# Dense experts with a Sinkhorn route: the route's iterations in a rhythm of seven steps, separate PSUM banks for gate and up, column maximum by TensorE and VectorE

### What does this kernel compute?

```python
def sinkhorn(cost, n_iters=20, epsilon=0.05):
    la = cost / epsilon
    for _ in range(n_iters):
        la = la - logsumexp(la, axis=-1, keepdims=True)     # over the 8 experts
        la = la - logsumexp(la, axis=-2, keepdims=True)     # over all 4096 tokens
    return jnp.exp(la)
...
pi = sinkhorn(-(xf @ gate_W.T))
_, top_idx = jax.lax.top_k(pi, 2)
g = jnp.einsum('nd,efd->enf', xf, W_gate)                   # 8 experts, f = 512
u = jnp.einsum('nd,efd->enf', xf, W_up)
y = jnp.einsum('enf,edf->end', silu(g) * u, W_down)
for k in range(2):
    out = out + y[top_idx[:, k], n_ar] * pi[:, k:k + 1]
```

### Which lines change?

The 19 iterations no longer stand one per step. They are in four rhythms of seven steps: five steps with an iteration (four in the last), and two without, in the second of which the logarithms of the span are subtracted. TensorE computes the total over partitions two or three steps behind in its own order, at the places that a table names. Gate has two PSUM banks, released by the silu, and up has three, released by the product; before, three pairs were released by the product. ScalarE waits for the gate alone. There are three silu and five product buffers, and the down projection lags four steps. The down projection has the product as its stationary operand, in four tiles of 128 tokens, so its result comes with tokens on the partitions and the transposes are dropped; it alternates between two banks. All additions to the residual come after steps 30 and 31 (two after 30, five after 31, the last after the final down projection, from PSUM). The guarded column maximum is computed by a TensorE transpose, a VectorE maximum and a TensorE matmul with a constant, instead of by GpSimd. The filler matmuls at the hand-over are placed anew: 8 at the end of the stage before, 3, 10 and 14 around the guarded iteration instead of 16 and 10.

```diff
-MIX_STEP = 23
 UP_EARLY = FC
-FIRST_STEP, PACE = 0, (1, 1)
+PERIOD = 7
+TOTALED_AT = ((2, "gate"), (2, "up"), (2, "up"), (2, "down"), (3, "gate"))
...
@@ -334,6 +333,7 @@
                     pe.wait_ge(S["shifted"], B - len(SCORE) + i + 1 if i < len(SCORE) else B)
                     fold["pe_set"](pe, i)
             fold["pe_last"](pe)
+            p.keep_running(bank[ATTN], 8)
...
+        self.total, self.col_max, self.cols_turned = p.bank[7][:, 64:64 + E0], p.bank[7][:, 0:E0], p.bank[7][0:E0, P:2 * P]
+        self.peak, self.peaks = sb("peak", [E0, 1]), sb("peaks", [E0, E0])
...
+        self.step_of, self.total_at, self.absorb_at, self.log_at = [], {}, {}, {}
+        for span, n in enumerate(self.SPANS):
+            for k in range(n):
+                self.step_of.append(span * PERIOD + 1 + k if self.step_of else 0)
+                later, behind = TOTALED_AT[k]
+                self.total_at.setdefault((self.step_of[-1] + later, behind), []).append(len(self.step_of) - 1)
+            self.absorb_at[self.step_of[-1] + 2] = span
+            self.log_at[(span + 1) * PERIOD - (span == len(self.SPANS) - 1)] = span
...
             v.tensor_reduce(self.col[:, :], self.columns(la), AX, ALU.max).then_inc(S["col_peaked"], 1)
+            dve.wait_ge(S["cols_turned"], i + 1)
+            c.link(v.tensor_reduce(self.peak[:, :], self.cols_turned, AX, ALU.max))
+            v.tensor_scalar(self.peaks[:, :], self.p.ident[0:E0, 0:E0], self.peak[:, 0:1], 1.0 / SHARE, ALU.mult, ALU.mult).then_inc(S["peaks_spread"], 1)
             dve.wait_ge(S["col_maxed"], i + 1)
             v.tensor_tensor(la[:], la[:], self.by_col(self.col_max), ALU.subtract).then_inc(S["col_shifted"], 1)
...
-    def pool_maxima(self, pool):
-        for i in range(self.GUARDED):
-            pool.wait_ge(self.S["col_peaked"], i + 1)
-            self.nc.gpsimd.partition_all_reduce(self.col_max[:, :], self.col[:, :], P, RMAX).then_inc(self.S["col_maxed"], 1)
+    def pe_turn_maxima(self, pe, i):
+        pe.wait_ge(self.S["col_peaked"], i + 1)
+        self.nc.tensor.transpose(self.cols_turned, self.col[:, :], self.p.ident[:, :]).then_inc(self.S["cols_turned"], 1)
+    def pe_spread_maxima(self, pe, i):
+        pe.wait_ge(self.S["peaks_spread"], i + 1)
+        self.nc.tensor.matmul(self.col_max, self.p.share[0:E0, :], self.peaks[:, :], start=True, stop=True).then_inc(self.S["col_maxed"], 1)
 
     def pe_total(self, pe, n):
 
@@ -800,27 +817,23 @@
     nc, bank = p.nc, p.bank
     ctx = ExitStack()
     sb = lambda k, shape, dt=F32: p.sb(f"{name}_{k}", shape, dt, ctx=ctx)
-    STEPS, RING, LAG, PAIRS_UP, Y = E0 * FC, 4, 3, 3, 6
-    silu, product = [sb(f"silu{i}", [P, T]) for i in range(2)], [sb(f"product{i}", [P, T]) for i in range(RING)]
-    yT, xn = p.Z[:].rearrange("p n d -> p (n d)").rearrange("p (e t) -> p e t", e=E0), p.x4
+    STEPS, SILUS, PRODUCTS, LAG, TAKE_LATER = E0 * FC, 3, 5, 4, 8
+    GATE, UP, Y, TURN = (0, 1), (2, 3, 4), (5, 6), 0
+    silu, product = [sb(f"silu{i}", [P, T]) for i in range(SILUS)], [sb(f"product{i}", [P, T]) for i in range(PRODUCTS)]
+    y, xn = p.Z[:].rearrange("p (e t) d -> p e t d", e=E0), p.x4
...
+    sums_at = {n: i for i, n in enumerate(plan.step_of)} if plan else {}
+    absorb_at, log_at, total_at = (plan.absorb_at, plan.log_at, plan.total_at) if plan else ({}, {}, {})
+    MIX_STEP = 27
+    MIXED_AT = {MIX_STEP + 3: (0, 1), MIX_STEP + 4: tuple(range(2, E0 - 1))}
...
+            def gate(n):
+                if plan and n % FC == 0:
+                    pe.wait_ge(p.w1_split, n // FC * 2 + 1)
+                if n >= len(GATE):
+                    pe.wait_ge(S["silued"], n - len(GATE) + 1)
+                three(bank[GATE[n % len(GATE)]], of_gate, n).then_inc(S["gated"], 1)
+            def up(n):
+                if plan and n % FC == 0:
+                    pe.wait_ge(p.w1_split, n // FC * 2 + 2)
+                if n >= len(UP):
+                    pe.wait_ge(S["multiplied"], n - len(UP) + 1)
+                three(bank[UP[n % len(UP)]], of_up, n).then_inc(S["upped"], 1)
...
                 e, c = n // FC, n % FC
+                o = bank[Y[e % len(Y)]]
                 pe.wait_ge(S["multiplied"], n + 1)
-                if c == 0 and e:
-                    pe.wait_ge(S["y_taken"], e)
-                nc.tensor.matmul(bank[Y][:, :], down[:, e, c, :], product[n % RING][:, :], start=(c == 0), stop=(c == FC - 1)).then_inc(S["narrowed"], 1)
-            def turn(e):
-                pe.wait_ge(S["y_taken"], e + 1)
-                if e:
-                    pe.wait_ge(S["mixed"], e)
-                elif plan:
-                    pe.wait_ge(plan.S["logged"], len(plan.SPANS))
+                if c == 0 and e >= len(Y):
+                    pe.wait_ge(S["y_taken"], e - len(Y) + 1)
                 for t in range(TT):
-                    last = nc.tensor.transpose(bank[TURN][:, t * P:(t + 1) * P], yT[:, e, t * P:(t + 1) * P], p.ident[:, :])
-                last.then_inc(S["y_turned"], 1)
+                    of_tile = slice(t * P, (t + 1) * P)
+                    last = nc.tensor.matmul(o[:, of_tile], product[n % PRODUCTS][:, of_tile], down[:, e, c, :], start=(c == 0 and t == 0),
+                                            stop=(c == FC - 1 and t == TT - 1))
+                last.then_inc(S["narrowed"], 1)
...
             for n in range(STEPS):
-                widen(n)
-                if plan and n == 1:
-                    p.keep_running(bank[Y], 16)
-                for i in range(plan.GUARDED if plan and n == 1 else 0):
-                    plan.pe_total(pe, i)
-                    p.keep_running(bank[Y], 10)
-                for i in hooks.get(n - 1, ()):
-                    plan.pe_total(pe, plan.GUARDED + i)
+                if plan and n == 2:
+                    for i in range(plan.GUARDED):
+                        plan.pe_turn_maxima(pe, i)
+                        p.keep_running(bank[Y[0]], 3)
+                        plan.pe_spread_maxima(pe, i)
+                        p.keep_running(bank[Y[0]], 10)
+                        plan.pe_total(pe, i)
+                    p.keep_running(bank[Y[0]], 14)
+                gate(n)
+                totals(n, "gate")
+                up(n)
+                totals(n, "up")
                 if n >= LAG:
                     narrow(n - LAG)
-                for e in mix_at.get(n, ()):
-                    turn(e)
-            for i in hooks.get(STEPS - 1, ()):
-                plan.pe_total(pe, plan.GUARDED + i)
+                totals(n, "down")
             for n in range(STEPS - LAG, STEPS):
                 narrow(n)
-            for e in sum((es for n, es in mix_at.items() if n >= STEPS), []):
-                turn(e)
-            p.keep_running(bank[0], 20)
+            p.keep_running(bank[1], 20)
...
             for n in range(STEPS):
-                act.wait_ge(S["upped"], n + 1)
-                if n >= 2:
-                    act.wait_ge(S["multiplied"], n - 1)
-                a(silu[n % 2][:, :], bank[n % PAIRS_UP * 2][:, :], ACT.Silu).then_inc(S["silued"], 1)
-                if n >= LAG and (n - LAG) % FC == FC - 1:
-                    take(n // FC - 1)
-                for i in hooks.get(n, ()):
-                    if i in plan.span_end:
-                        plan.act_absorb(act, plan.span_end[i])
-                        if n < STEPS - 1:
-                            act.preload_act_table_set("silu_and_others")
-            take(E0 - 1)
+                act.wait_ge(S["gated"], n + 1)
+                if n >= SILUS:
+                    act.wait_ge(S["multiplied"], n - SILUS + 1)
+                a(silu[n % SILUS][:, :], bank[GATE[n % len(GATE)]][:, :], ACT.Silu).then_inc(S["silued"], 1)
+                if n >= TAKE_LATER and n % FC == 0:
+                    take((n - TAKE_LATER) // FC)
+                if n in log_at:
+                    plan.act_absorb(act, log_at[n])
+                    act.preload_act_table_set("silu_and_others")
+            take(E0 - 2)
...
             if plan:
-                plan.pool_maxima(pool)
+                pool.wait_ge(plan.S["col_summed"], plan.GUARDED)
                 for n in range(SPLIT_EARLY, 2 * E0):
                     p.split["low"](pool, n)
...
-            def mix(i):
-                dve.wait_ge(S["y_turned"], i + 1)
+            mixed = []
+            def mix(i, of_expert):
+                if mixed:
+                    dve.wait_ge(S["mixed"], len(mixed))
                 for t in range(TT):
-                    last = v.scalar_tensor_tensor(out=p.XB[:, t, :], in0=bank[TURN][:, t * P:(t + 1) * P], scalar=p.mix[:, t, i:i + 1],
-                                                  in1=p.XB[:, t, :], op0=ALU.mult, op1=ALU.add)
+                    last = v.scalar_tensor_tensor(out=p.XB[:, t, :], in0=of_expert[:, t, :], scalar=p.mix[:, t, i:i + 1], in1=p.XB[:, t, :],
+                                                  op0=ALU.mult, op1=ALU.add)
```

(90 more changed lines are left out.)

### Where does the old version spend its time?

How to read it: one execution, slowest core, us unless ns; L and a number is a source line. 1 busy time by engine, 2 the same in 40 slices (tenths; PEclk the granted TensorE clock), 3 DMA queues, 4 the chain that set the end, 5 groups by cost and what they waited for, 6 DMA issues and landing times. The chain is left out here.

```text
span 325.7 us, 4440 instructions; the slowest of 8 cores (319.3 to 325.7 us)
## 1 busy us (share of the span) xinstructions
PE 274.4 (84%) x1488; PEld 180.4 (55%) x1488; DVE 221.3 (68%) x619; ACT 120.5 (37%) x224; POOL 75.3 (23%) x96
## 2 busy tenths in 40 slices
PE   8969989999968497888799999787987998979760
PEld 3535978987744354454456764353645645445350
DVE  3886552999975988989868654593996664006571
ACT  2671154545314124344463224211104466733410
POOL 3450061636500840000000000038443310110211
PEclk9999987999979779999999999899999999999995
DMA  6888899000000000000000000017867300000001
GB/s 181 224 246 196 183 318 336 28 1 2 0 1 2 0 0 1 0 2 0 0 0 1 0 2 1 0 31 165 193 149 160 85 4 0 2 3 0 0 2 39
DMA packets 15692, 20.83 MB, mean 64 GB/s; under 512 B 3600, under 2 KB 9888, under 8 KB 15664
## 3 DMA queue, kind: packets, MB, share of 16 engines
q1 hardware_dynamic: 14880, 19.37, 22.5%
q10 hardware_dynamic: 784, 1.11, 1.6%
HBM read 13.86 MB, written 0.26 MB: 43 GB/s over the span
## 5 line engine op out<-in xcount | busy, mean ns | idle before, releaser
L90 PE MATMUL bank<-ballast 128*128 128x512 bf16 x215 | 53.0, 395 | 4.8 <-DVE own_la_latent_peak L1371 1.8
L843 PE MATMUL bank<-XT_high,own_w_high 128*128 128x512 f32 x64 | 36.4, 568 | 3.2 <-PEq L161 3.2
L90 PEld LDWEIGHTS bank<-ballast 128*128 128x128 bf16 x215 | 21.2, 103 | 28.7 <-issue 8.6
L906 ACT ACTIVATE own_ffn_silu<-bank 128x512 f32<-128x512 f32 x32 | 18.7, 597 | 46.5 <-PE bank L843 46.4
L853 PE MATMUL bank<-own_ffn_product,own_w_raw 128*128 128x512 f32 x64 | 34.7, 630 | 0.2 <-ACT Z L900 0.2
L1371 DVE TENSOR_REDUCE own_la_latent_peak<-bank 128x1 f32<-128x512 f32 (+3 forms) x44 | 26.8, 638 | 11.4 <-PE bank L1216 11.1
L967 DVE TENSOR_TENSOR own_ffn_product<-own_ffn_silu,bank 128x512 f32<-128x512 f32 x32 | 21.7, 682 | 11.4 <-DVE XB L954 5.7
L1330 ACT ACTIVATE own_la_prob<-bank 128x512 f32<-128x512 f32 (+1 forms) x44 | 23.0, 559 | 16.5 <-PE bank L1240 11.0
L843 PE MATMUL bank<-XT_low,own_w_high 128*128 128x512 f32 x64 | 26.1, 409 | 0.0
L843 PE MATMUL bank<-XT_high,own_w_low 128*128 128x512 f32 x64 | 26.0, 406 | 0.0
L1132 POOL TENSOR_TENSOR own_la_parts<-own_la_kr,own_la_parts 128x512 fp32r<-128x512 f32 x2 | 2.6, 1281 | 100.4 <-ACT own_la_parts L1343 100.4
(11 more groups left out here) (323 smaller groups left out, 572.6 us busy)
## 6 DMA issues: line engine op xcount, KB each, us to landing
own_w_raw<-in_ffn_w SPq DMA_DIRECT2D x8, 768.0 KB, 14.1
own_la_stack<-own_la_parts SPq DMA_DIRECT2D x20, 128.0 KB, 2.6
own_la_stack<-Z SPq DMA_DIRECT2D x20, 128.0 KB, 2.5
X<-in_x SPq DMA_DIRECT2D x8, 256.0 KB, 7.0
w_wk<-in_wk SPq DMA_DIRECT2D x1, 512.0 KB, 6.5
w_wqT<-in_wqT SPq DMA_DIRECT2D x1, 512.0 KB, 6.2
w_wv<-in_wv SPq DMA_DIRECT2D x1, 512.0 KB, 6.7
w_wo<-in_wo SPq DMA_DIRECT2D x1, 512.0 KB, 6.6
```

Source lines behind the costliest of these rows:

```text
L90: self.nc.tensor.matmul(bank[:, :], self.ballast[:, 0:P], self.ballast[:, :], start=True, stop=True)
L843: last = nc.tensor.matmul(o[:, :], matrix[of_weight][:, e, c * P:(c + 1) * P], p.XT_parts[of_token][:, :], start=(i == 0), stop=(i == len( ...
L906: a(silu[n % 2][:, :], bank[n % PAIRS_UP * 2][:, :], ACT.Silu).then_inc(S["silued"], 1)
```

### What were the times without the change?

| what | value |
|---|---|
| time, median of 3 runs | 331.24 us (329.23 to 337.29) |
| profiled execution, its own time | 327.67 us |
| its span, slowest core (all cores 319.3 to 325.7) | 325.7 us |
| TensorE busy, share of the span | 274.4 us, 84% |
| VectorE busy | 221.3 us, 68% |
| ScalarE busy | 120.5 us, 37% |
| GpSimd busy | 75.3 us, 23% |
| mean granted clock of the cores | 0.958 to 0.984 |
| the 32 transposes of the experts' results on TensorE | 4.9 us busy |
| VectorE busy in 120 to 170 us / in 170 to 200 us | 44.7 of 50 / 19.2 of 30 us |
| TensorE busy in 120 to 170 us / in 170 to 200 us | 41.4 of 50 / 30.0 of 30 us |

### Faster or slower?

The kernel now needs 4.9% less time.

The changed kernel took 314.70 us (median of four runs, 313.77 to 316.95) where the kernel before took 332.31 us (median of four, 329.23 to 337.29). The ratio is 0.951 with a 95% interval of 0.941 to 0.961: faster, by 4.9%. Some executions of every kernel show a lower granted clock on one die and take longer; the ratios in this document leave them out, while the times in us are medians of all executions.

The account below looks back on a forecast made before the run. VectorE bounds the first 19 steps, TensorE the rest; 85 us of work plus 4 us beside GpSimd ends near 191 instead of 203.9 us. With new waits and the column maximum, about 9.5 us off gives 321.5 us, range 315.5 to 328.5.

Parts of the forecast that it names:

- What bounds the kernel: Expert stage: VectorE bounds the first 19 steps, TensorE the rest; spreading iterations over 28 steps fills most of some 17 us idle.
- The sum of VectorE's work: Expert stage: iterations, products, absorbing, additions and top two make 85 us of VectorE work, unchanged by the spreading.
- a slower stretch beside GpSimd: Expert stage: VectorE runs slower beside GpSimd, estimated at some 4 us on top of its 85 us of work.
- The reserve for new waits: Expert stage: with little slack on both engines, new waits of 2 to 4 us, for totals and at the four logarithms.
- the opening: Start of VectorE's summed work in the expert stage, taken at about 102 us.
- The down projection on TensorE: Expert stage: eight passes of 128 columns cost +4 us over 32 steps, against 4.9 us of transposes dropped.
- The feared slow end: Expert stage: unhidden weight loads add 0.5 us per step, 16 us in all, ending near 337 us; slower by over 2%: 0.08.
- The fear that TensorE has little room: Expert stage: VectorE and TensorE both need about 18 us per rhythm of seven steps, leaving little slack.
- The column maximum: Guarded iteration of the expert stage: computing it by TensorE and VectorE saves 1 to 2 us.
- "Later stages shift as they are": Behind the expert stage: later stages move with its gain of about 9.5 us, otherwise unchanged.

### Why the forecast had the direction right and the size wrong

**The main cause.** VectorE had the same work in the expert stage before and after (84.4 and 84.3 us busy), and the stage lasts as long as this work and VectorE's idle time together. The change took 15.5 us of the idle time away, and the stage became 15.6 us shorter, from 110.3 to 94.7 us. The largest part is the spreading of the 19 iterations over 26 of the 32 steps: before, the last 13 steps ran at TensorE's rate, and VectorE was idle for 9.4 of their 26.8 us up to the last product. With the iterations put back to one per step and the rest as changed, the stage took 104.3 us on average, 9.6 us more. The spreading alone doesn't do it: put into the kernel before, it made the stage 4.0 us longer (114.4 us on average) and the time 1.2% longer, because, as its trace reads, the last five pairs of transposes and addition then queue at the end on one bank, and because the silu is late behind each span's logarithms. It pays together with a down projection that needs no transposes and with gate banks of their own; with three pairs of banks under a common release, one bank for the down projection and a silu that waits for up, and the rest as changed, the stage took 100.2 us.

**What bounds the kernel: right.** The forecast said that VectorE bounds the first 19 steps, TensorE the rest, and that spreading fills VectorE's waits. VectorE's unchanged busy time and the experiment with one iteration per step show it. That both engines then need about the same time holds as well: in the changed kernel's stage TensorE was busy for 90.7 of 94.7 us and had 4.0 us of room. That the spreading needs the other edits to pay was not in the forecast.

**The sum of VectorE's work: right in kind, too high, the term that was mis-sized.** From the opening exponential to the last addition the forecast had 85 us of work, 4 us for a slower stretch beside GpSimd and, between its 12.9 us from that sum and its final 9.5 us, about 3.4 us in reserve for new waits: 92.4 us. The trace has 86.5 us (103.66 to 190.16 us on core 7). In these are 1.8 us of waits for totals and about 2.0 us lost beside GpSimd (0.89, 0.81, 0.19 and 0.14 us in four operations, at the end of this document), so 82.7 us of work. The work was 2.3 us too high. Its largest error is that all 19 iterations were priced at 2.5 us, though the first of each of the four spans has no column scale to apply (19 iterations, 15 such scales) and took 1.88 us, 2.5 us in all; the additions, 9.6 us instead of 9.0, go the other way. The stretch beside GpSimd was 2.0 us too high.

**The reserve for new waits: too large.** The forecast took 2 to 4 us off for new waits, for totals and at the four logarithms. Measured were 1.8 us for totals and no wait at the logarithms, 1.6 us less than the reserve. That these waits are small is no accident of the rhythm: with three pairs of banks, gate and up released together by the product again, and one bank for the down projection, they grew by 5.8 us and the stage by 5.5 us. The forecast had not priced the banks at all; it took TensorE's lead for given. The three terms, 2.3, 2.0 and 1.6 us, and 0.2 us by which the opening came earlier than assumed are the difference between the 9.5 us forecast and the 15.6 us that the stage gained.

**The time itself.** The stage explains 6.1 of the 6.8 us by which 314.70 us lies below the forecast of 321.5 us, and the stages behind it, below, cost 1.7 us that were not forecast. The remaining 2.4 us lie within the scatter of the times: the forecast started from 331.24 us, and the same kernel took 329.31 and 327.56 us in later rounds. The slowest core of the profiled executions became 12.6 us faster, the medians of the times 17.6 us.

**The down projection on TensorE: too dear.** The forecast counted 0.97 us for eight passes of 128 columns against 0.85 us for the two passes of 512 columns before, 4 us over 32 steps. A step of TensorE without a total took 2.27 us after (176.00 to 178.27 us) and 2.24 us before (195.03 to 197.27 us), so it was 0.03 us a step, 1 us in all. The feared slow end, weight loads that aren't hidden, didn't come: the 256 loads take 0.19 us each, but the matmuls start 0.10 to 0.11 us apart, so loads run under the matmuls and overlap each other. The fear that TensorE has little room was right: 6.9 us of added fillers made the stage 3.0 us longer.

**The column maximum: right.** 1 to 2 us were forecast; with GpSimd computing it again the stage took 1.0 to 1.5 us more on seven of the eight cores. Beside it, the fillers at the hand-over stand where the granted clock was 1.00 through the whole stage on every core; before, it was 0.85 over the first 11 us on core 0, 0.82 over the next 19 us, and 0.95 to 0.98 over the stage on the eight cores. It can be only a small part of the gain, as the stage's length hardly follows the clock: before, the four cores at 0.97 to 0.98 without a slow second stretch took 109.9 to 110.3 us and the four at 0.95 took 110.3 to 111.4 us. And with one iteration per step, the one core at 1.00 through the whole stage still took 103.5 us. How much the fillers at the start are worth alone wasn't tried.

**"Later stages shift as they are": wrong.** Six additions now follow the last product, and TensorE, whose 20 fillers end earlier, sat idle for 4.5 us before the next transposes, against 0.7 us before. The granted clock was 0.50 in the 5 us that follow, and the way from the end of the expert stage to the last projection of the next stage took 37.1 us on average where it had taken 36.3 us. With 38 fillers instead of 20 it took 35.7 us. In the last stage, the 32 matmuls of the down projection took 5.1 to 5.2 us on five of the eight cores and 3.6 us on the others, where before they took 5.2 us on one core and 3.5 to 3.6 us on seven; why wasn't pursued. So the spans fell by 13.9 us (median of the cores), not by 15.6 us.

### What carries over to other kernels?

When two engines take turns as the bound, first write down the busy time of each in the whole stage: the larger sum is the floor (here, after the change, TensorE's 90.7 of 94.7 us, and 6.9 us more of its work cost 3.0 us), and work of the one that is idle late should be moved next to the work of the other, at a fixed ratio of steps. The move pays only if no serial chain is left behind it: look what the moved work delays (here transposes and additions over one bank), and let each buffer be released by its own last reader, so that the feeding engine keeps its lead (here the stage took 5.5 us more when gate and up shared a release, the silu waited for up and the down projection had one bank). An engine that now ends earlier leaves a hole in front of the next stage; fillers must be counted again.

### What did the hardware show that was not expected?

- Eight float32 matmuls with 128 columns, each with a stationary operand of its own, cost TensorE only 0.03 us more than two with 512 columns: a step of TensorE took 2.27 us against 2.24 us. The result came in the other layout at that price, and 32 transposes (4.9 us busy) could go.
- VectorE operations on two tensors in SBUF took up to three times as long while GpSimd worked on the low halves of the weights, and those on one tensor did not (the reciprocal of 128x32 took 0.35 us there as elsewhere). In the changed kernel on core 7:

```profile
104.12 0.35 DVE L775 RECIPROCAL plan_row_scale<-plan_row 128x32 f32<-128x32 f32 x1
104.50 1.31 DVE L776 TENSOR_TENSOR plan_scaled<-plan_e,plan_row_scale 128x256 f32<-128x256 f32 x1
105.85 0.69 DVE L777 TENSOR_REDUCE plan_col<-plan_scaled 128x8 f32<-128x256 f32 x1
...
111.36 1.24 DVE L767 TENSOR_TENSOR plan_scaled<-plan_e,plan_col_scale 128x256 f32<-128x256 f32 x1
...
113.47 0.42 DVE L776 TENSOR_TENSOR plan_scaled<-plan_e,plan_row_scale 128x256 f32<-128x256 f32 x1
```

  GpSimd worked from 101.6 to 112.3 us. The same operation took 1.31 us inside and 0.42 us behind that stretch. The Trainium skill, page "SBUF — State Buffer", section "SBUF: two separate sides", says that a VectorE operation with two SBUF inputs and a GpSimd operation that reads SBUF share a pair of ports, and that whichever starts second is blocked for the whole of the other. The trace agrees in kind: the delays are 0.1 to 0.9 us, never more than one GpSimd operation of 1.3 us.
- After 4.5 us without a matmul the granted clock was 0.50, TensorE's level of 1.2 GHz, over 5 us of the next projections. In the kernel before the gap was 0.7 us on core 0 and on core 3 alike, with four transposes and a second gap of 1.7 us behind it on both; over the next projections the clock was 0.66 on core 0 (208.9 to 213.9 us) and 1.00 on core 3 (203.9 to 213.9 us), so these gaps alone did not decide it. The Trainium skill, page "TensorE: Matmul & The Clock Gate", section "What's actually happening", names the same two levels, idle at half clock and busy at full clock; the trace agrees.
